# A reordered unit loop in a recommendation tower: contraction ahead of the Gram products

## The diff under test

On PE, contract(i+1) now comes ahead of gram(i-1), and transposes(i+2) ahead of shuffle(i-1). The four parts of zx_weights move: part 0 behind transposes(1) in pass -1, parts 1 and 2 to the head of pass 0, part 3 to pass 1 ahead of contract(2). On ACT the copy of the contraction, wt_copy(i+1), comes ahead of the Gram copy zq_base(i-1) and the root std_y(i). On DVE merged_scales moves from pass 0 to pass -1. At the end two parts of top2 of tile 2 move behind the linear layer of the last tile, and the transposes of that tile's output come ahead of top1_dense. No arithmetic is added or taken away.

```diff
--- before.py
+++ after.py
@@ -561,15 +561,19 @@
                 if 0 < i < NU:
                     expand_bias(i)
                     expand(i)
+                if i == 0:
+                    zx_weights(1)
+                    zx_weights(2)
+                if i == 1:
+                    zx_weights(3)
+                if 0 <= i + 1 < NU:
+                    contract(i + 1)
                 if 0 <= i - 1 < NU:
                     gram(i - 1)
-                if 0 <= i + 1 < NU:
-                    contract(i + 1)
                 if i == -1:
                     x_sums()
                     expand_bias(0)
                     expand(0)
-                    zx_weights(0)
                 if 0 <= t and k == 1:
                     flat_linear(t, 2)
                 if 0 < t and k == 2:
@@ -577,12 +581,12 @@
                     top2(t - 1, 3)
                 if 0 <= t and k == 3:
                     top1(t, 0)
+                if 0 <= i + 2 < NU:
+                    transposes(i + 2)
+                if i == -1:
+                    zx_weights(0)
                 if 0 <= i - 1 < NU:
                     shuffle(i - 1)
-                if 0 <= i + 2 < NU:
-                    transposes(i + 2)
-                if -1 <= i <= 1:
-                    zx_weights(i + 2)
                 if 0 <= t and k == 1:
                     flat_linear(t, 3)
                 if 0 <= t and k == 2:
@@ -598,7 +602,7 @@
                 if 0 <= t and k == 0:
                     flat_linear(t, 0)
                     flat_linear(t, 1)
-                if 0 < t and k == 0:
+                if 0 < t < NT - 1 and k == 0:
                     top2(t - 1, 0)
                     top2(t - 1, 1)
                 if 0 <= t and k == 1:
@@ -611,10 +615,12 @@
             flat_linear(NT - 1, 2)
             flat_linear(NT - 1, 3)
             flat_linear(NT - 1, 4)
+            top2(NT - 2, 0)
+            top2(NT - 2, 1)
             top2(NT - 2, 2)
             top2(NT - 2, 3)
+            z_transposes(NT - 1)
             top1_dense()
-            z_transposes(NT - 1)
             top3(NT - 2)
             top1(NT - 1, 0)
             top1(NT - 1, 1)
@@ -775,12 +781,12 @@
                     squares(i, 1)
                 if 0 <= t and k == 2:
                     std_o(t)
+                if 0 <= i + 1 < NU:
+                    wt_copy(i + 1)
                 if 0 <= i - 1 < NU:
                     zq_base(i - 1)
                 if 0 < i < NU:
                     std_y(i)
-                if 0 <= i + 1 < NU:
-                    wt_copy(i + 1)
                 if i == -1:
                     x_sums_copy()
                     squares(0, 0)
@@ -1099,7 +1105,6 @@
                     z_weights()
                 if i == -1:
                     merge_mask()
-                if i == 0:
                     merged_scales()
                 if i == 3:
                     merge_weights()
```

## What the kernel has to compute

```python
x = layer_norm(dense_t @ Wd.T, gd, bd)
y = layer_norm(jnp.einsum('bnd,ed->bne', sparse_t, Ws), gs, bs)
y = jnp.einsum('bne,pn->bep', y, Wsi)
y = layer_norm(y, gsi, bsi)
y = jnp.swapaxes(y, 1, 2)
T = jnp.concatenate([x[:, None, :], y], axis=1)
Z = jnp.einsum('bnd,bmd->bnm', T, T)
Zflat = Z[:, TRIL_I, TRIL_J]
out = layer_norm(Zflat @ Wl.T, gl, bl)
...
h = jnp.concatenate([z, r_dense_t], axis=1)
h = jnp.maximum(h @ W_top1 + b_top1, 0.0)
h = jnp.maximum(h @ W_top2 + b_top2, 0.0)
y = h @ W_top3
```

## Where the time went without the edit

| | before |
|---|---|
| median of the timed runs | 190.42 us |
| time of the profiled execution | 189.11 us |
| span of its trace | 187.3 us |
| PE busy | 152.9 us (82%) |
| DVE busy | 114.8 us (61%) |
| ACT busy | 68.2 us (36%) |
| POOL busy | 105.8 us (56%) |
| chain that ended last | PE 59%, DVE 22%, ACT 7%, issue 7%, DMA 3% |

### One profiled run, no edit

The page is one execution under the profiler, slowest core; times in us unless marked ns, Lnnn a source line. Parts: engine busy times, 40 slices in busy tenths (PEclk is TensorE's granted clock), DMA queues, the critical chain, the costliest instruction groups (busy, mean ns, idle before and its releaser), DMA issues.

```text
span 187.3 us, 5301 instructions
## 1 busy us (share of the span) xinstructions
PE 152.9 (82%) x2211; PEld 103.7 (55%) x2211; DVE 114.8 (61%) x269; ACT 68.2 (36%) x184; POOL 105.8 (56%) x112
## 2 busy tenths in 40 slices
PE   0498997594795968489978989999998999879884
PEld 0374623443453565345566855667677667565573
DVE  1778844628536447964688784678877468860320
ACT  3006641202326284124353352534426235421121
POOL 6877877777777787877777777777840000000000
PEclk9999999879589589969999999999999999999999
DMA  6946674653444111111111111111110000000000
GB/s 178 330 126 193 210 194 112 144 156 83 120 132 139 26 28 26 27 25 28 32 27 28 32 28 25 32 24 30 31 21 3 0 3 3 0 5 3 0 0 0
DMA packets 6965, 12.21 MB, mean 65 GB/s; under 512 B 2445, under 2 KB 2701, under 8 KB 6718
## 3 DMA queue, kind: packets, MB, share of 16 engines
q1 hardware_dynamic: 3470, 8.41, 14.9%
q0 software_dynamic: 3328, 3.41, 9.2%
q10 hardware_dynamic: 144, 0.05, 0.1%
HBM read 11.87 MB, written 0.00 MB: 63 GB/s over the span
## 4 chain that ended last, share of the span: by engine, by line
PE 59%; DVE 22%; ACT 7%; issue 7%; DMA 3%; SPq 1%; ACTq 0%; DVEq 0%
PE pq L347 9%; PE po L434 8%; PE ph L547 5%; DVE vary L851 5%; PE pq L338 5%; PE pw L367 4%; PE pg L421 4%; PE pv L389 4%; PE ph L480 3%; PE ph L468 3%; DMA dts<-denset 3%; DVE prod L831 3%; DVE var L835 3%; ACT embt L637 2%; PE po L508 2%
## 5 line engine op out<-in xcount | busy, mean ns | idle before, releaser
L320 POOL DMA_INDIRECT emb<-table,idx x104 | 102.5, 986 | 32.2 <-issue 31.2
L851 DVE TENSOR_REDUCE vary<-sq 128x16 f32<-128x512 f32 x32 | 20.4, 678 | 14.2 <-ACT sq L654 11.8
L367 PE MATMUL pw<-sel,emb 128*128 128x192 f32 (+4 forms) x128 | 21.9, 314 | 5.2 <-DVE emb L843 4.7
L831 DVE TENSOR_TENSOR prod<-pq,emb 128x384 f32<-128x384 f32 (+1 forms) x16 | 9.5, 591 | 24.1 <-PE pq L347 24.0
L367 PEld LDWEIGHTS pw<-sel,emb 128*128 128x128 f32 x128 | 19.1, 191 | 6.9 <-DVE emb L843 5.2
L654 ACT ACTIVATE sq<-pv 128x512 f32<-128x512 f32 x32 | 17.3, 591 | 13.6 <-PE pv L389 13.6
L861 DVE TENSOR_TENSOR tt<-pv,invy 128x512 f32<-128x512 f32 x32 | 20.6, 686 | 0.6
L347 PEld LDWEIGHTS pq<-g,embt 128*128 128x128 f32 x104 | 14.9, 213 | 10.6 <-ACT embt L637 8.1
L347 PE MATMUL pq<-g,embt 128*128 128x128 f32 x104 | 17.0, 308 | 4.4 <-ACT embt L637 4.4
L406 PEld LDWEIGHTS pg<-tt 128*32 128x32 f32 x1024 | 11.7, 112 | 12.7 <-issue 12.1
L642 ACT ACTIVATE std<-var,a_sb 128x6 f32<-128x6 f32 (+1 forms) x16 | 4.8, 300 | 37.9 <-DVE var L835 37.9
(11 more groups left out here) (138 smaller groups left out, 203.0 us busy)
## 6 DMA issues: line engine op xcount, KB each, us to landing
wl<-wlt SPq DMA_DIRECT2D x8, 256.0 KB, 2.8
emb<-table,idx POOLq DMA_INDIRECT x104, 3.1
mw<-wlt SPq DMA_DIRECT2D x4, 256.0 KB, 3.4
wb<-wlt SPq DMA_DIRECT2D x3, 256.0 KB, 3.5
w1s<-w SPq DMA_DIRECT2D x3, 256.0 KB
b_sb<-pack_b SPq DMA_DIRECT2D x1, 648.5 KB, 7.4
dts<-denset SPq DMA_DIRECT2D x1, 512.0 KB, 6.1
w1s<-w SPq DMA_DIRECT2D x1, 512.0 KB, 7.9
```

The lines of the kernel that those rows point to most:

```text
L320: pool.indirect_dma_start(emb[:, k, :], None, table, bass.IndirectOffsetOnAxis(ap=idx[:, k:k + 1], axis=0)).then_inc(gathered[u], 16)
L367: mm = pe.matmul(pw[(t * UPT + mm_) % 2][:, (lo - UR * mm_) * PR:(hi - UR * mm_) * PR], lhs, sel[:, c, lo - b0:hi - b0, :].rearrange("p j ...
L851: dve.tensor_reduce(vary[u % 2][:, s * UR:(s + 1) * UR], sq[:, s, :].rearrange("p (b q) -> p b q", q=PR), AX.X, ALU.add).then_inc(vary_rea ...
```

## A guess before measuring

TensorE, nearly full from about 80 us, was taken to bound the kernel, losing time in waits before that. Terms of 1.9, 3.3 and 3 us sum to 8.2 us saved, forecasting 182.5 us, range 178.5 to 188 us.

## On the chip

The edit saved 5.2% of the run time.

The median falls from 190.67 us (188.53 to 191.7, four runs) to 180.01 us (179.55 to 180.59, four runs). The ratio is 0.9478 with a 95% interval of 0.9388 to 0.9568. Since single runs of a kernel are the longer the less clock they were granted (the old one from 186.52 us at a mean clock of 0.963 to 195.19 us at 0.912), ratios here, and all medians from here on, count only the runs within 1.5% of their kernel's fastest. Counted so, the old kernel has 190.42 us here and 187.15 and 187.87 us beside the experiments. In microseconds the change is therefore worth 7 to 10 us. A ratio need not equal the quotient of the medians. The profiled execution took 180.45 us with a span of 178.7 us, where before it was 189.11 and 187.3 us.

What follows compares the result with a forecast made beforehand.

Steps and rivals of the forecast that it cites:

- the direction: Whole kernel: chance 0.74 of faster by over 2%, 0.21 of within 2%, 0.05 of slower by over 2%.
- The sum of 8.2 us: Waits of TensorE before about 80 us: gains of 1.9, 3.3 and 3 us, all from idle time.
- First term: Ahead of unit 1's contraction: one part of zx_weights, 1.88 us, runs inside its 3.51 us wait, giving about 1.9 us.
- Second term: DVE, 42.99 to 46.29 us: merged_scales one pass earlier, where DVE is idle, returns about 3.3 us of shuffle's wait.
- Third term: Shuffle's remaining 8.8 us of waits, now filled by transposes whose result copy stands behind the root: a third, 3 us.
- The counter-argument: Earlier contractions wait about 1 us for scaled rows, not 0.18; in most units, 16 times 0.5 us cancel 8.2: 190 us.
- The floor by the gathers: Last gather issued at 137.68 us, its unit transposed at 152.04 us; with about 3 us landing, at most some 11 us gained.
- The tail, neutral: End of the kernel: no gain or loss, since what moves there only changes places within the same waits.

Runs made afterwards that it cites:

- the last two experiments: Kernel before with merged_scales and zx_weights moved, loop in old order: 183.55 us; kernel after with four unread filler products: 178.92 us; both against 187.87 us.

## Afterwards

### Why the prediction was right, and where it was not

**The main cause.** The change took the kernel from 190.67 to 180.01 us, and all of it comes from the first 82 us of the span, where the copies, roots and weight preparation of other engines held TensorE up. Two effects share it. TensorE's idle time fell from 34.4 to 29.2 us, and the same products took 149.5 instead of 152.9 us, since its granted clock, which had stood at 0.50 (1.2 GHz) in four stretches of 3 to 7 us, stayed up for most of them. The clock's part is shown by a kernel in the old order with 11 products added that nobody reads, placed in TensorE's waits. Its clock stood at 1.00 in the whole stretch. Its span was 181.2 us against 187.3, though its idle time and filler together were no less than the old idle time, and its median was 183.94 us against 187.15 of the old kernel beside it (ratio 0.9863, 0.9713 to 1.0012). The part of the waits shows with filler in both kernels: at full clock the old order has a span of 181.2 us and the new one 176.6 us.

The traces of all kernels side by side, in us:

| kernel | span | TensorE busy | TensorE idle | clock lacking, first 90 us | clock, 31 to 82 us |
|---|---|---|---|---|---|
| before | 187.3 | 152.9 | 34.4 | 10.2 | 0.82 |
| merged_scales moved | 184.0 | 153.8 | 30.2 | 10.2 | 0.80 |
| zx_weights moved | 180.9 | 150.1 | 30.8 | 5.1 | 0.90 |
| loop order changed | 182.7 | 150.6 | 32.1 | 5.1 | 0.90 |
| both moves, old order | 180.0 | 150.7 | 29.3 | 6.8 | 0.87 |
| the whole change | 178.7 | 149.5 | 29.2 | 3.4 | 0.97 |
| before, 11 filler products (9.5 us) | 181.2 | 154.6 | 26.6 | 0 | 1.00 |
| whole change, 4 filler products (3.4 us) | 176.6 | 150.6 | 26.0 | 0 | 1.00 |

**An estimate of the shares.** Of the 8.6 us of span 3.4 us are busy time and 5.2 us idle time of TensorE. Two rates give more to the clock. The filler gave back 6.1 us for 10.2 us of lacking clock, or 0.6 us for each, and the change gave back 6.8 us of it: 4.1 us. Two runs of the old kernel, with spans of 184.7 and 187.5 us at mean clocks of 0.963 and 0.945, differ by 2.8 us of span and by 3.5 us of lacking clock, or 0.8 us for each: 5.4 us. So the clock is worth some 3.4 to 5.4 us and the waits the rest, and nothing here settles it closer.

**The time, 182.5 us, and the direction: right, and partly by luck.** 180.01 us lies inside the range of 178.5 to 188 us. The sum of 8.2 us was meant as idle time alone, of which only 5.2 us went; the clock, which it left out, made up 3.4 us.

**First term, zx_weights fills the wait of the second contraction, 1.9 us: the mechanism right, the size too small.** With this part alone the kernel took 181.9 us against 187.15. The term let one part of zx_weights, 1.88 us, run in the wait of 3.51 us. Two parts, 3.60 us, run there, and a third one, 1.98 us, runs in a second wait in pass 1, which fell from 3.39 to 0.42 us. Idle time fell by 3.6 us in all, and two low stretches of the clock went with it (5.1 us lacking instead of 10.2).

**Second term, merged_scales off DVE's way, 3.3 us: right in the trace.** With this part alone the span was 3.3 us shorter, at 184.0 us, with the clock lacking as much as before in other places. The timed runs, 185.39 us against 187.15 with a ratio between 0.9597 and 1.01, don't confirm the size.

**Third term, a third of the remaining waits for the Gram merge, 3 us: the size right, the way to it only in part.** With the loop order alone the kernel took 184.46 us against 187.15, 2.7 us less. The waits for the merge fell by 6.7 us, far more than a third, and those for the copy of the transposes by 3.6 us, from 4.4 to 0.8. The contractions, now earlier, waited 12.0 us for their scaled rows instead of 4.7 and took 7.3 us of it back. The term counted neither of these two (the prediction held the longer waits of the contractions against itself as a risk only), and that the three come out at its 3 us is luck. The clock that was lacking fell from 10.2 to 5.1 us as well, which a price by the length of waits leaves out.

**That the terms add up: not borne out by the traces, open by the times.** Alone the three parts took 4.2, 3.6 and 2.3 us off TensorE's idle time, 10.1 us in all, where the whole change took 5.2. Their spans fell by 3.3, 6.4 and 4.6 us, 14.3 us in all against 8.6. One trace of the old kernel stands behind all of these differences, and by the ratios the parts save 1.5, 3.1 and 1.4% and the whole 5.2% (4.3 to 6.1), which is no clear gap. The two preparation moves together, without the loop order, took 183.55 us against 187.87 of the old kernel beside them, no better than moving zx_weights alone, while waits of 1.97 and 2.71 us stayed ahead of the shuffle and the clock fell there for 6 to 7 us each time.

**The counter-argument, contractions that wait about 1 us: seen, but it did not decide.** The fear was 0.5 us in each of 16 units, 8 us in all. In the unit named, the wait grew from 0.18 to 1.10 us. With the loop order alone these waits grew by 7.3 us, nearly what was feared, while the other waits fell by 10.3 us; in the whole change they grew by 2.4 us, from 4.7 to 7.1. At full clock the new order needs 72.85 us from unit 6 to unit 15 and the old one 71.60 us. Four waits for gathered rows in this stretch come to 1.17 us, about the difference, so the early contraction seems to cost next to nothing: the waits for the merge and for the copy of the transposes went down in its place.

**The floor by the gathers: right.** The change left 6.0 us between the issue of the last gather and the transposes of its unit, where there were 14.4 us. With the filler added 3.7 us were left (136.52 to 140.24 us), and the transposes waited five times for gathered rows. Of the 10.09 us gained up to unit 6, 1.5 us were lost again by the end.

**The tail, neutral: right.** It takes 16.39 instead of 16.18 us from the last shuffle to the last product.

On the clock the Trainium skill agrees in kind: its page "TensorE: Matmul & The Clock Gate", section "HAM oscillation — how this bites in real kernels", describes a kernel whose bursts of products are cut by waits and run at 1.2 GHz again and again. By its price, the time at low clock times (1 − 1.2/2.4), the 20.5 us at half clock before would cost an estimated 10.2 us. With the filler the kernel's own products took 7.8 us less and the span 6.1 us less, so here the price is an upper bound, and the measurement decides.

What stays open: nobody tried the copy order on ScalarE apart from the order on TensorE, nor the moves in the tail alone, so what each of these adds was not measured. The whole change was never timed beside its parts.

### What to carry to other kernels

Read the granted clock beside the waits before pricing a reordering: where it stands at 0.50 behind a wait, the wait can cost more than its length. Do not add up the gains of several edits that shorten waits in the same stretch: here 10.1 us of idle time by parts were 5.2 us together. An order that only turns one long wait into two short ones can still pay, as with the loop order on top of the other two moves, where idle time stayed at 29 us and 3.4 us less clock was lacking. When a reordering moves a block of work, follow each part of it to its new place before pricing it. A filler of products that nobody reads, put where TensorE waits, shows about how much of a kernel's time is lost clock. And where single runs of one kernel differ by 4%, compare kernels that ran side by side.

### What the runs showed of the hardware that was not expected

The clock fell around waits that look short. In the kernel before it stood at 0.50 from 60 us, behind a wait of 1.97 us, and from 81 us, behind waits of 2.71 and 0.58 us; after the change it stood at 0.50 from 71 to 73 us behind waits of 0.95 and 1.45 us. A wait of 1.56 us before 69.85 us, in the kernel before, was followed by no fall. Added work, 11 products of 0.86 us each, made a kernel 3.2 us faster by the medians (the interval just reaches no change).

The lost clock also differs from run to run of one kernel, and the time with it. In three runs of the kernel before, beside the last two experiments, the spans were 184.7, 186.1 and 187.5 us at mean granted clocks of 0.963, 0.954 and 0.945. The kernel after with the filler stayed within 178.38 to 180.1 us in all of its runs.
